# How two attention layers hand over to the next layer, half by half: another order of the exit's steps, and fewer unread products

### Which function is being tuned?

```
h = tok(x)                                   # A
h = h + attn(layernorm(h))                   # B: 4 heads of 16, relative positions
h = h + ffn(layernorm(h))                    # C: causal attention, then M: routed experts
h = h + cosine_attention(layernorm(h))       # D
h = h + gelu_experts(layernorm(h))           # E

# B:
score = (content_score + rel_shift(pos_score)) / sqrt(64)
ctx = softmax(score) @ v ; return ctx @ Wout + bout
# C and the start of M:
att = softmax(where(causal, q @ k.T / sqrt(16), -1e30)) ; x = x + (att @ v) @ wo.T
flat = rmsnorm(x) ; probs = softmax(flat @ router_w.T)      # top 2 of 8 experts
```

### What does the change do?

In both attentions the sum of the first half moves from behind tile 2 to behind tile 1 of the last group, its spread from tile 3 to tile 5, its scaling from tile 4 to tile 6, and its projection from tile 5 to behind the last product. VectorE forms the second half's weights and sum before it takes the first half's residual, and scales the second half right behind the residual add of the first. The unread products become 3 and 3 instead of 4 and 6 at the exit of B, 3 instead of 16 ahead of the scores of C, and 2 instead of 4 at the exit of C. The router's logits of the first half follow its own transpose.

```diff
@@ TensorE, B
                     def tail_b(j):
-                        if j == 3:
+                        if j == 5:
                             exit_spread("B", 0)
-                        elif j == 5:
-                            pe.wait_ge(sem("padded"), 5)
-                            exit_out("B", 0, wout_b[:], D + 1)
                     AB.tensor(pe, scores_b, ..., tail=tail_b)
+                    pe.wait_ge(sem("padded"), 5)
+                    exit_out("B", 0, wout_b[:], D + 1)
                     exit_spread("B", 1)
                     exit_out("B", 1, wout_b[:], D + 1)
-                    keep_busy(4)
+                    keep_busy(3)
                     turn_half(0, 1)
-                    keep_busy(6)
+                    keep_busy(3)
                     turn_half(1, 2)
@@ TensorE, C
                     pe.wait_ge(sem("padded"), 7)
-                    for n in range(12, 16):
-                        pe.wait_ge(sem("C_rope"), n)
-                        keep_busy(4)
+                    pe.wait_ge(sem("C_rope"), 13)
+                    keep_busy(3)
                     pe.wait_ge(sem("C_rope"), 16)
                     def tail_c(j):
-                        if j == 3:
+                        if j == 5:
                             exit_spread("C", 0)
-                        elif j == 5:
-                            exit_out("C", 0, wo_c[:], D)
                     AC.tensor(pe, scores_c, lambda x, j: v_pad[:, j, x // 2, :], tail=tail_c)
+                    exit_out("C", 0, wo_c[:], D)
                     exit_spread("C", 1)
                     exit_out("C", 1, wo_c[:], D)
-                    turn_half(0, 3)
-                    keep_busy(4)
-                    turn_half(1, 4)
+                    keep_busy(2)
                     for j in range(2):
+                        turn_half(j, 3 + j)
                         pe.wait_ge(sem("M_fm"), 2 * j + 1)
@@ VectorE, B (C is changed in the same way)
                             if x == AB.groups - 1:
-                                if j == 2:
+                                if j == 1:
                                     exit_sum("B", 0)
-                                elif j == 4:
-                                    exit_weights("B", 1)
+                                elif j == 6:
                                     exit_scaled("B", 0)
@@ into_causal(j), behind the residual add
+                        if not j:
+                            exit_scaled("B", 1)
@@
+                    exit_weights("B", 1)
+                    exit_sum("B", 1)
                     into_causal(0)
-                    exit_sum("B", 1)
-                    exit_scaled("B", 1)
                     causal_normal(0)
```

More of the change, by code:

```diff
@@ L1853, in _ @@
                             if x == AC.groups - 1:
-                                if j == 2:
+                                if j == 1:
                                     exit_sum("C", 0)
-                                elif j == 4:
-                                    exit_weights("C", 1)
+                                elif j == 6:
                                     exit_scaled("C", 0)
@@ L1865, in into_swiglu @@
                                              f_tok[:, part], ALU.add))
+                        if not j:
+                            exit_scaled("C", 1)
                         step(v.tensor_tensor(sq[:, part], f_tok[:, part], f_tok[:, part], ALU.mult))
@@ L1877, in swiglu_normal @@
                             .then_inc(sem("normalised"), 1)
+                    exit_weights("C", 1)
+                    exit_sum("C", 1)
                     into_swiglu(0)
-                    exit_sum("C", 1)
-                    exit_scaled("C", 1)
                     swiglu_normal(0)
```

### What did one profiled run look like?

One profiled execution on the slowest core, in us unless ns is written; L12 is line 12 of the kernel. 1 busy time (PEld: TensorE's weight loads), 2 busy tenths in 40 slices (PEclk: granted clock), 3 DMA queues, 4 the chain that ended last, 5 costly groups with the idle time before them and its releaser, 6 DMA issues. The chain is left out here.

```text
span 2175.6 us, 22777 instructions
## 1 busy us (share of the span) xinstructions
PE 1652.4 (76%) x7564; PEld 1194.2 (55%) x7564; DVE 1563.7 (72%) x2676; ACT 1177.7 (54%) x2058; POOL 494.1 (23%) x366
## 2 busy tenths in 40 slices
PE   5579887964969977874787988797487897887078
PEld 2368655633647755641555865564255685665054
DVE  5379776787478977768557978677846896766864
ACT  3147464474736636546563746455654573744646
POOL 5220101511540000421172010060144100033107
PEclk9779898787888989877886999887797898987578
DMA  7330200020041200003015020001103202001000
GB/s 292 97 97 11 88 1 6 20 97 30 5 108 53 80 15 1 5 20 116 10 37 122 12 91 1 5 20 58 68 0 88 75 11 87 1 1 58 0 11 6
DMA packets 33851, 103.60 MB, mean 48 GB/s; under 512 B 9115, under 2 KB 17629, under 8 KB 30254
## 3 DMA queue, kind: packets, MB, share of 16 engines
q1 hardware_dynamic: 32672, 99.07, 14.8%
q10 hardware_dynamic: 1053, 3.01, 0.4%
HBM read 67.27 MB, written 9.31 MB: 35 GB/s over the span
## 5 line engine op out<-in xcount | busy, mean ns | idle before, releaser
L836 DVE TENSOR_TENSOR probsT<-ring,probsT 128x512 fp32r<-128x512 f32 (+3 forms) x512 | 322.8, 637 | 119.5 <-ACT probsT L830 118.2
L830 ACT ACTIVATE probsT<-ring 128x512 fp32r<-128x512 f32 (+3 forms) x512 | 284.8, 558 | 212.9 <-PE ring L805 211.4
L805 PE MATMUL ring<-columns_sb,probs 128*128 128x128 f32 x1856 | 313.8, 286 | 62.0 <-ACT probs L1507 31.9
L950 POOL TENSOR_TENSOR probsT<-probs,probsT 128x512 fp32r<-128x512 f32 x224 | 291.3, 1300 | 184.8 <-ACT probsT L1340 168.1
L805 PEld LDWEIGHTS ring<-columns_sb,probs 128*128 128x128 f32 x1856 | 232.1, 145 | 144.7 <-DVE probsT L836 46.3
L1353 ACT ACTIVATE probs<-scores,nmax 128x1024 f32<-128x1024 f32 (+7 forms) x256 | 236.7, 925 | 81.5 <-DVE nmax L1588 81.5
L1588 DVE TENSOR_REDUCE nmax<-scores 128x1 f32<-128x1024 f32 (+7 forms) x256 | 252.3, 987 | 19.2 <-PE scores L1170 13.4
L505 POOL TENSOR_TENSOR st<-st,exponents 128x8 f32<-128x8 f32 (+2 forms) x36 | 53.9, 1501 | 818.1 <-DVE st L1868 378.2
L818 PE MATMUL context<-probsT,v_pad 128*128 128x512 f32 x448 | 200.6, 448 | 0.0
L1340 ACT ACTIVATE probsT<-probs 128x512 fp32r<-128x512 f32 x224 | 141.5, 632 | 88.1 <-PE context L1217 51.0
L821 PE MATMUL context<-probsT,v_pad 128*128 128x512 f32 x448 | 171.5, 384 | 3.1 <-DVE probsT L836 3.1
(11 more groups left out here) (400 smaller groups left out, 3652.0 us busy)
## 6 DMA issues: line engine op xcount, KB each, us to landing
region<-kept_m_hi SPq DMA_DIRECT2D x4, 2304.0 KB, 11.8
region<-kept_e_hi SPq DMA_DIRECT2D x4, 2048.0 KB, 9.3
region<-kept_m_lo SPq DMA_DIRECT2D x4, 1536.0 KB, 6.6
a_gate<-in_gateT SPq DMA_DIRECT2D x12, 512.0 KB, 3.5
halves<-in_gateT SPq DMA_DIRECT2D x12, 512.0 KB, 4.4
q_late<-q SPq DMA_DIRECT2D x16, 256.0 KB, 4.1
region<-kept_e_lo SPq DMA_DIRECT2D x4, 1024.0 KB, 4.8
region<-region SPq DMA_DIRECT2D x12, 256.0 KB, 4.5
```

Of the source, the lines that this page charges most:

```text
L805: ins = nc.tensor.transpose(R[k % 2][:, chunk(a)], probs[:, x % 2, a, chunk(j)], ident[:])
L830: nc.scalar.activation(probsT[:, 0, m % SPLIT, w:HALF], R[k % 2][:, w:HALF], ACT.Copy)\
L836: nc.vector.tensor_tensor(probsT[:, 1, m % SPLIT, w:HALF], R[k % 2][:, w:HALF], f(probsT[:, 0, m % SPLIT, w:HALF]), ALU.subtract).then_inc ...
L950: nc.gpsimd.tensor_tensor(probsT[:, 1, n % SPLIT, :], hidden[:, n % 3, :], f(probsT[:, 0, n % SPLIT, :]), ALU.subtract)\
```

### How fast was the old version?

| | us |
|---|---|
| time, median of 3 | 2178.32 |
| time of the profiled execution | 2177.43 |
| its span in the profile | 2175.6 |
| TensorE matmul busy | 1652.4 (76%) |
| VectorE busy | 1563.7 (72%) |
| ScalarE busy | 1177.7 (54%) |
| GpSimd busy | 494.1 (23%) |

### What happened to the run time?

Run time went down by 1.5%.

| | before | after |
|---|---|---|
| time, median, us | 2178.93 (2176.24 to 2183.63, 4 runs) | 2146.88 (2144.2 to 2148.79, 4 runs) |
| time of the profiled execution | 2177.43 | 2148.79 |
| its span | 2175.6 | 2147.0 |
| TensorE matmul busy | 1652.4 | 1636.7 |
| VectorE busy | 1563.7 | 1563.7 |

The ratio is 0.985, 95% interval 0.983 to 0.987: 32 us less. VectorE is busy for as long as before, to a tenth of a microsecond; TensorE is busy for 15.7 us less, at a lower mean clock.

A forecast was written before the change was run, and what follows sets the result against it. Bound: a chain of short dependent steps between TensorE, ScalarE and VectorE, not any engine's throughput. Terms of 4, 2.4 and 0.3 us make 6.7 a sequence, 27 in four; less 1.5 a sequence, 21 remain: 2157 us, 2144 to 2171 (8 in 10).

The forecast's parts named there:

- Waits in the tails: Tail tiles of both attentions: both TensorE waits go; second half's residual add 1.8 and 2.2 us earlier, together 4 us.
- The second half's sum first: Attention exits: second half's sum, started at 249.42 although its copy ended at 248.39, comes first; no size of its own.
- The start of C: Start of second attention: with 3 unread products for 16, scores start when the keys are ready; 2.4 us a sequence.
- Fewer unread products at the turns of the exits: At the turns: fewer filler products on TensorE save 0.3 us in a sequence.
- The clock: TensorE, 11 unread products for 30: clock low more often; an estimated 1.5 us taken back in each sequence.
- The feared case: Second attention's tiles: low clock lasts into them, costs 9 us in each sequence, 2187 us; slower given 0.06.

### Why was the prediction right, and where its sizes were off?

Forecast were 2157 us, with 2144 to 2171 as the range; measured were 2146.88, a gain of 32 us where 21 were forecast. The direction held, and so did the two main mechanisms, the waits in the tails and the products ahead of the second attention. The tails were sized too small, the products too large, and the order of the second half was not seen as a part of its own.

**The main cause.** Most of the gain, 22.6 of the 32 us, comes from the last eight tiles of each attention, in which TensorE no longer stops for the exit of the first half. Both attentions end with eight tiles whose transposes TensorE issues in program order. In the kernel before, the first half's exit stood among them and made TensorE wait for VectorE twice. With that exit moved alone (sum one tile earlier, transpose of the weights behind tile 5, projection behind the last product) the kernel took 2154.55 us against 2177.17: 22.6 us. With the second half's sum put first as well, 2151.1 against 2178.04: 26.9 us. The fewer unread products bring the rest, some 4 to 7 us by the medians and the ratios, and the intervals of the ratios still overlap (0.983 to 0.987 and 0.9864 to 0.9899). In the first tail of B before, the transposes of the fifth tile started at 238.67 us and those of the seventh at 243.28, though the bank that they write had been free since 237.04 and 240.63 and their input had long been complete: the first half's exit stood before them. "Trainium Architecture — The Big Picture" of the Trainium skill says, under "Inside one NeuronCore", that each engine has its own instruction stream and that engines meet only through semaphores; the trace agrees, with 1.6 and 2.6 us in which these transposes stood behind the exit's steps, which waited for VectorE.

**Waits in the tails** (forecast: the second residual add comes 1.8 us earlier in B and 2.2 in C, 16 us in four sequences). This is the term that was mis-sized. Measured from VectorE's work on the first of the eight tiles it came 2.7 and 3.1 us earlier, 23.1 us in all (in four sequences 77.0 us in B and 66.0 in C became 66.1 and 53.7). VectorE's work on the last tile came 4.0 and 3.2 us earlier, for the 3.5 and 2.6 forecast of the last product. In B this is what the two waits and the projection that left the tail had taken, 1.19, 1.68 and 1.08 us. Part of the 23.1 us is the new order of the second half, next.

**The second half's sum first** was counted only as the 1 us by which the sum had been late. With the old order put back alone the new kernel takes 2159.59 us, 12.7 more. In C the two residual adds then lie 5.65 to 6.08 us apart instead of 4.04, since the second half's sum stands behind the first half's residual add and the first steps of its normalisation, and TensorE pauses 2.31 us for it; its projection then takes 1.97 us. With the old unread products the same order is worth only some 4 us beside the moved exit (2151.1 for 2154.55 us), which the runs do not resolve. Changed alone in the kernel before it gave nothing (ratio 0.9997): there the tail ends with the first half's projection already done, and the residual that could have used the time waits for the second half's copy. The value of a reordering depended on what stood beside it.

**The start of C** (forecast: 2.4 us in each sequence, 9.6). Measured 7.8: 2.6 us in three sequences and nothing in the third one, where the 16 products had run at full clock in 4.02 us instead of 6.1 to 6.5. The step took one sequence's row for all four.

**Fewer unread products at the turns of the exits** (forecast 0.3 us a sequence, 1.2 in all): not seen in the new kernel, where the stretches behind the turns, up to the second rope sum of C and up to the router's logits, were 0.3 and 0.8 us longer. With only the products and the router's place changed the first was 1.5 us shorter, the second 3.1 longer.

**The clock** (forecast: 1.5 us taken back in each sequence, 6 in all). The new kernel lost 6.3 us in three stretches against the one that has both reorderings and the old products: 2.6 in the exit of C (a tail took 7.07 us at clock 1.00 and 8.40 at 0.80, in two sequences), 1.8 on the way to rope (0.43 us at a time) and 1.9 on the way to the logits. The last came with the router's place and the products beside it, for with these alone put back it was gone. So the size is about that of the forecast, in one profiled execution of each. Against the kernel before, the way to rope and to the logits show only 1.1 us, since the reordering alone had shortened them by about 2.6. "TensorE: Matmul & The Clock Gate" of the Trainium skill says, in "What's actually happening", that a gate passes a part of the clock's pulses depending on how busy TensorE has been; the traces agree in that with 76 fewer matmuls and the same order the mean granted clock was 0.829 instead of 0.843.

The terms with their measured sizes: 23.1 + 7.8 - 1.1 = 29.8 us; everything else was 1.3 us longer, and the span of the profiled execution, the slowest of the four, fell by 28.6 us. For the products, the turns and the clock together the forecast had 4.8 us (9.6 + 1.2 - 6), near the 4.2 us between the medians with both reorderings in place. That is in part luck: with the moved exit alone the same products went with a time 5 us longer (2159.59 for 2154.55 us, not clear of the noise), which nothing in the forecast allowed for. The feared case, that the low clock would last into the second attention's tiles, did not come: from its first row maximum to its last group it took 240.1 us before and 240.6 after.

### What carries over to other kernels?

A side job put among pipelined tiles stops the tiles unless its input is ready when its turn comes; place its steps one or two tiles behind what they read, and the last one behind the pipeline. When the side job is off the path, look next at the half that ends the stage: its first step has to come before the other half's long vector work. Judge such changes together: the order that gave nothing alone was worth some 4 us beside the moved exit, and 12.7 beside the moved exit and the fewer products. Count unread products by where they stand: 16 of them cost 2.6 us ahead of a waiting engine at the low clock, nothing at the full one, and with fewer of them later stretches at a lower clock took back about as much as they had cost.

### What did the runs show of the hardware?

- Behind a pause TensorE was mostly slower, but not always. With the exit moved and the old order of the second half, a wait of 2.31 us in C was followed by four transposes in 1.03 us in seven of eight exits and in 0.60 us in one, and by eight projections in 1.97 us in all eight. In the new kernel, behind 0.46 us, the transposes took 0.60 us in all four exits and the projections 1.10 us in two and 1.96 or 1.97 us in two.
- The granted clock can fall without a long pause. In the first sequence of the new kernel it went from 1.00 to 0.50 at 248.4 us, and TensorE had not been idle for more than 0.98 us at a time since 235 us.
- The same instructions met either clock in different sequences of one execution. The tail of C had a granted clock of 0.80, 1.00, 1.00 and 0.80 in the four sequences of the new kernel and lasted 8.40, 7.06, 7.07 and 8.40 us; with the old products it had 1.00 in all four and 7.06 to 7.08 us.
- On the way to rope a clock of 0.71 for 1.00 cost only 0.43 us of 10.66; VectorE is busy there for 9.7 us. The mean clock alone does not give the time: the kernel before took 11.25 us there at 0.96 in its second sequence, with six unread products ahead of the second turn.
